# Reordering one pipelined step of a gated attention block: a low part, a small copy, two loads and a filler

**Profile.** The page is one execution under the profiler, slowest core; times in us unless marked ns, Lnnn a source line. Parts: engine busy times, 40 slices in busy tenths (PEclk is TensorE's granted clock), DMA queues, the critical chain, the costliest instruction groups (busy, mean ns, idle before and its releaser), DMA issues.

```text
span 479.5 us, 8151 instructions
## 1 busy us (share of the span) xinstructions
PE 444.7 (93%) x2984; PEld 402.6 (84%) x2984; DVE 402.6 (84%) x751; ACT 238.9 (50%) x372; POOL 273.0 (57%) x245
## 2 busy tenths in 40 slices
PE   7989989799999999799999999799999999999975
PEld 7879889688989988699888898699888887897975
DVE  4998789998878897878968898888959888489987
ACT  3681662563383634636265734726345534538253
POOL 2574852673597447753587726954476534953621
PEclk9999999999999999899999999999999999999999
DMA  8741310303114140311305050221202130011002
GB/s 268 261 131 42 113 45 2 131 2 117 60 46 130 43 136 0 133 44 57 123 1 164 13 176 1 87 89 44 89 1 89 44 124 10 1 46 44 1 1 89
DMA packets 30536, 35.95 MB, mean 75 GB/s; under 512 B 1952, under 2 KB 28064, under 8 KB 30496
## 3 DMA queue, kind: packets, MB, share of 16 engines
q1 hardware_dynamic: 29408, 33.85, 21.6%
q10 hardware_dynamic: 1088, 1.57, 0.9%
HBM read 24.93 MB, written 10.49 MB: 74 GB/s over the span
## 4 chain that ended last, share of the span: by engine, by line
PE 30%; POOL 21%; DVE 20%; issue 20%; ACT 5%; DMA 2%; SPq 0%; DVEq 0%; POOLq 0%; ACTq 0%
PE ps L1474 28%; POOL ek_lo L231 4%; POOL xk_lo L231 3%; DVE y L757 3%; POOL hid_lo L231 2%; POOL emb L495 2%; POOL a_rows L495 2%; DVE hid_lo L903 2%; DVE xk L827 2%; PE ps L1480 2%; DVE emb_lo L654 2%; DVE y L751 1%; DVE ek_sums L690 1%; ACT y L1207 1%; POOL x_beta L495 1%
## 5 line engine op out<-in xcount | busy, mean ns | idle before, releaser
L1474 PE MATMUL ps<-w_hi,hid_hi 128*128 128x256 f32 x288 | 71.7, 287 | 0.8 <-issue 0.5
L1474 PE MATMUL ps<-w_lo,hid_hi 128*128 128x256 f32 x288 | 70.6, 280 | 0.0
L1474 PEld LDWEIGHTS ps<-w_hi,hid_hi 128*128 128x128 f32 x288 | 54.1, 188 | 1.8 <-issue 1.2
L1474 PEld LDWEIGHTS ps<-w_lo,hid_hi 128*128 128x128 f32 x288 | 54.4, 189 | 0.2
L757 DVE RECIPROCAL y<-y 128x512 f32<-128x512 f32 x16 | 53.5, 3347 | 0.3
L1474 PE MATMUL ps<-a_hi,w_hi 128*128 128x512 f32 x128 | 50.8, 396 | 1.2 <-DVE hid_lo L903 1.2
L1474 PE MATMUL ps<-a_hi,w_lo 128*128 128x512 f32 x128 | 50.7, 396 | 0.0
L903 DVE SCALAR_TENSOR_TENSOR hid_lo<-ps,neg_b,hid 128x512 fp32r<-128x512 f32 x60 | 41.6, 735 | 7.2 <-ACT hid L1302 7.2
L1296 ACT ACTIVATE hid_hi<-ps,b 128x512 fp32r<-128x512 f32 x60 | 38.0, 687 | 19.2 <-PE ps L1474 19.2
L231 POOL TENSOR_TENSOR ev_lo<-res,ev_hi 128x1024 fp32r<-128x1024 f32 x8 | 19.0, 2380 | 48.3 <-ACT ev_hi L1235 48.3
L1474 PE MATMUL ps<-w_hi,hid_lo 128*128 128x256 f32 x288 | 41.3, 284 | 3.4 <-DVE hid_lo L903 3.1
(11 more groups left out here) (256 smaller groups left out, 1332.0 us busy)
## 6 DMA issues: line engine op xcount, KB each, us to landing
x_in<-in_x SPq DMA_DIRECT2D x8, 512.0 KB, 4.6
emb<-in_ctx SPq DMA_DIRECT2D x8, 512.0 KB, 3.9
x_beta<-in_x SPq DMA_DIRECT2D x8, 512.0 KB, 4.4
out<-out_sb SPq DMA_DIRECT2D x7, 512.0 KB, 2.9
room<-norm SPq DMA_DIRECT2D x6, 512.0 KB, 2.7
y<-room SPq DMA_DIRECT2D x24, 128.0 KB, 2.9
room<-hid SPq DMA_DIRECT2D x6, 512.0 KB, 2.7
hid<-room SPq DMA_DIRECT2D x24, 128.0 KB, 3.0
```

The costliest lines, as they stand in the source:

```text
L1474: return pe.matmul(o, s, m, start=start, stop=stop, skip_group_check=True)
```

**Timings so far.**

| what | value |
|---|---|
| median of 3 runs | 482.02 us (479.37 to 484.89) |
| the profiled execution's own time | 481.24 us |
| its span in the profile | 479.5 us |
| TensorE matmul (PE) busy | 444.7 us, 93% |
| TensorE weight load (PEld) busy | 402.6 us, 84% |
| VectorE (DVE) busy | 402.6 us, 84% |
| ScalarE (ACT) busy | 238.9 us, 50% |
| GpSimd (POOL) busy | 273.0 us, 57% |
| granted TensorE clock, mean | 0.996 |
| x_in and x_beta loads | 8 each, 512 KB, 4.6 and 4.4 us to landing |
| moves through DRAM (room) | 6 of each kind, writes 2.7 us, reads of 128 KB 2.9 and 3.0 us |

**Task.**

```python
emb = layernorm(x) + ctx
q, k, v = emb @ wq + bq, emb @ wk + bk, emb @ wv + bv
ek, ew = exp(k - max(k)), exp(w - max(w))       # w: pos_bias inside a band of 64, 0 outside
y = sigmoid(q) * (ew @ (ek * v)) / (ew @ ek)
a = layer_norm(y @ wo + bo + emb)
x = x + tanh(g_xattn) * layer_norm(relu(a @ w1 + b1) @ w2 + b2 + a)
n = layernorm(x); n_prev = n moved down by one row
r = sigmoid((mu_r * n + (1 - mu_r) * n_prev) @ W_r.T)
k = (mu_k * n + (1 - mu_k) * n_prev) @ W_k.T
out = x + tanh(g_ffn) * r * (square(relu(k)) @ W_v.T)
```

**Modification.** Six edits. SyncE loads x for the residual of batch i, and x of batch i+3, ahead of the final move of step i, where they stood at the start of the next step. GpSimd makes the low part of y before it adds the output bias to the embedding. The small copy of the key sums into rows goes from VectorE to ScalarE, for the batches of the steps. ScalarE copies the moved tile (`turned_copy`) before the second sums copy (`sums_high(i, 1)`), not behind it. On TensorE the filler `add_hidden(b, 1)` is split: its high part goes ahead of the wait for the low part of the weighted values, its low part stays where all of it was.

```diff
@@ -277,6 +277,9 @@
         def ek_low(eng, n):
             low(eng, by_columns(ek_lo), by_squares(ek_square), by_columns(ek_hi), ek_hi_done, n + 1, ek_lo_done)
 
+        sum_slots = ek_rows.rearrange("p (c k r) -> p c k r", c=DC, k=3)[:, :, :, 0:TT]
+        sum_copies = ek_sums.rearrange("p (c k j) -> p c k j", c=DC, k=1).to_broadcast([P, DC, 3, TT])
+
         def make_emb(eng, n, p):
 
             eng.wait_ge(ctx_landed, 16 * (n + 1))
@@ -446,21 +449,21 @@
                 load_unit(sp, u)
 
             def step(i, p):
-                if has(i - 1):
-                    load_again(i - 1)
-                if has(i + 2):
-                    load_x(i + 2)
                 if has(i + 1):
                     spread_keys(i + 1)
                 if has(i + 2):
                     load_ctx(i + 2, p)
                 if has(i - 2):
                     store(i - 2)
+                load_again(i)
+                if has(i + 3):
+                    load_x(i + 3)
                 if not is_last(i):
                     spread_fin(i - 1)
 
+            load_again(0)
+            load_x(3)
             run_steps(sp, step)
-            load_again(BATCH - 1)
             store(BATCH - 2)
             for h in range(2):
                 sp.wait_ge(out_done, BATCH + h)
@@ -573,9 +576,9 @@
                     delta_of(pool, a)
                     xk_low(pool, a)
                     xr_low(pool, a)
+                y_low(pool, i)
                 if has(d):
                     emb_plus_bo(d, 1 - p)
-                y_low(pool, i)
                 if has(e):
                     stats("head", e)
                 if has(a):
@@ -689,11 +692,10 @@
                     dve.wait_ge(ek_done, DC * n + c + 1)
                     dve.tensor_reduce(tile(ek_sums, c, TT), tile(ek_t, c, T).rearrange("p (j t) -> p j t", j=TT), AX_X,
                                       ALU.add).then_inc(ek_summed, 1)
-                dve.wait_ge(ek_summed, DC * (n + 1))
-                after(dve, sums_done, 2 * n)
-                dve.tensor_copy(ek_rows.rearrange("p (c k r) -> p c k r", c=DC, k=3)[:, :, :, 0:TT],
-                                ek_sums.rearrange("p (c k j) -> p c k j", c=DC, k=1).to_broadcast([P, DC, 3, TT])
-                                ).then_inc(ek_rows_done, 1)
+                if n < FIRST_EK:
+                    dve.wait_ge(ek_summed, DC * (n + 1))
+                    after(dve, sums_done, 2 * n)
+                    dve.tensor_copy(sum_slots, sum_copies).then_inc(ek_rows_done, 1)
 
             def keys_low(n):
 
@@ -1222,6 +1224,12 @@
                     act.wait_ge(ek_landed, keys_moved(n))
                     act.activation(by_columns(ek_hi), by_squares(ek_square), ACT.Copy).then_inc(ek_hi_done, 1)
 
+            def place_sums(n):
+
+                act.wait_ge(ek_summed, DC * (n + 1))
+                act.wait_ge(sums_done, 2 * n)
+                act.activation(sum_slots, sum_copies, ACT.Copy).then_inc(ek_rows_done, 1)
+
             def sums_high(n, part):
 
                 act.wait_ge(sums_done, 2 * n + part + 1)
@@ -1367,12 +1375,13 @@
                 if d == FIRST_EK:
                     act.wait_ge(v_done, d)
                     emb_high(d)
+                if has(a):
+                    turned_copy(a)
                 sums_high(i, 1)
                 if i == 1:
                     unit_high(6)
                     unit_high(7)
                 if has(a):
-                    turned_copy(a)
                     mixed_high(a)
                     mixed_r_high(a)
                     relu_k(a)
@@ -1388,6 +1397,8 @@
                 hidden_high(b, 3)
                 if i == 1:
                     normalise("head", e, x_in)
+                if has(d):
+                    place_sums(d)
                 normalise("mid", i, res)
                 a_high(i)
                 if has(d):
@@ -1684,7 +1695,7 @@
                         last = mm(bank(relu_pair(n, q), b), w_hi[2 + k][:, m * P:(m + 1) * P], tile(a_lo, k, T), False, k == DC - 1)
                 last.then_inc(w1_done, 1)
 
-            def add_hidden(n, q):
+            def add_hidden(n, q, high=True, rest=True):
 
                 _, hi, lo = hid_of(n, q)
 
@@ -1699,11 +1710,14 @@
                     return o
 
                 hi_lo, hi_only = (w_hi, w_lo), (w_hi,)
-                if q == 0:
-                    after(pe, ff_sum_done, DC * n)
-                pe.wait_ge(hid_hi_done, 2 * (NQ * n + q + 1))
-                for a in range(TT):
-                    add(hi_lo, hi, a, False)
+                if high:
+                    if q == 0:
+                        after(pe, ff_sum_done, DC * n)
+                    pe.wait_ge(hid_hi_done, 2 * (NQ * n + q + 1))
+                    for a in range(TT):
+                        add(hi_lo, hi, a, False)
+                if not rest:
+                    return
                 pe.wait_ge(hid_lo_done, 2 * (NQ * n + q + 1))
                 for a in range(TT):
                     last = add(hi_only, lo, a, True)
@@ -1816,7 +1830,8 @@
                     turn_emb(d, 1 - p)
                 pe.wait_ge(ev_hi_done, i + 1)
                 pe.wait_ge(sums_lo_done, 2 * i + 1)
-                weigh(i, 1, 2, ev_hi, ev_lo, ev_lo_done, num_done, lambda: add_hidden(b, 1))
+                weigh(i, 1, 2, ev_hi, ev_lo, ev_lo_done, num_done, lambda: add_hidden(b, 1, high=False),
+                      lambda: add_hidden(b, 1, rest=False))
                 if has(d):
                     keys(d)
                 if has(a):
```

**Effect.** Change in run time: -2.8%.

The kernel after takes 469.32 us (median of 4 runs, 468.55 to 470.67) beside 483.45 us for the kernel before in the same comparison (4 runs, 479.37 to 486.15): a ratio of 0.972, 95% interval 0.964 to 0.980, or 14.1 us less. The profiled execution took 468.55 us, with a span of 466.8 us at a granted clock of 0.996.

The account below looks back on a forecast made before the run. TensorE was taken to bound the steady step, stopping only for late low parts; about 8 us from y's low part and 2.5 us from the split filler, some 10.5 of 482.0 us, gave 471.5 us, range 465 to 479 us.

Parts of the forecast that it names:

- small copy of the key sums: Sums copy in the hidden layer's chain: leaves VectorE for ScalarE, claimed too small to count, no size given.
- the four waits that it averaged to 1.9 us: TensorE's waits for the hidden layer's low part on VectorE, 170 to 396 us: 7.5 us in total.
- Y's low part ahead of the bias: GpSimd's new order makes y's low part 2.4 us earlier: 1.3 us for each of six steps, about 8 us.
- The split filler with the loads: TensorE's high products fill a 0.64 us gap: 5 us, half lost waiting for second mix's low part, 2.5 us stay.
- earlier x loads: Free the queue during the final move, so the mix starts sooner and the filler's loss stays small; no separate size.
- The risk that was named: ScalarE's moved-tile copy delays the sums if the move lands late: 2 us for each of seven steps, kernel 485.5 us.

**Why the prediction was right, and where one step of it was wrong.**

The time was foreseen: 471.5 us with 465 to 479 as the range, and 469.32 us was measured. The way to it was foreseen only in part, and that the sum came so close is partly luck: one term was put at nothing, and another was large enough to stand for both.

**The main cause.** In the kernel before, a copy of 24 elements per partition on VectorE was blocked until a GpSimd instruction of 2.4 us had ended, in some steps: 0.18 us when it was free, 2.43 us when it was not. Behind it stood the hidden layer's low part, and behind that TensorE, which waited 2.87 us in such a step, and after one of two such waits ran at the lower clock for some 4 us, another 1.5 us. With the copy alone moved to ScalarE the kernel took 472.56 us beside 483.49 us, 10.9 of the 14.1 us that the whole change brings. With the copy left on VectorE in its place, but made by a reduction, it took 473.08 us. That the copy waits for GpSimd is shown by these two. It does not make the copy's move indispensable: with all of the change except this move the kernel took 473.01 us, 3.7 us more than with all of it, because the other edits give the blocked chain room.

**The step that failed.** The prediction said of the small copy of the key sums that it leaves VectorE "and is too small to count", and put it at nothing. In the step whose rows it read (226.78 to 280.99 us) the copy took 0.18 us, and TensorE waited 0.59 us. Over the four waits that it averaged to 1.9 us, the waits were 2.87, 0.59, 2.87 and 1.19 us, the long ones where the copy took 2.43 us. The group of this instruction in the trace before (shortest, median, longest, in ns):

```profile
L694 DVE COPY ek_rows<-ek_sums x8: 177/892/2430, 21.8 to 362.6; 128x24 f32<-128x24 f32 x8
```

In the chain of waits, 1.97 us stood between the copy and the low part in the step with the first long copy, under "issue". A busy time that varies by more than ten times for the same shape was the sign that was passed over.

**Y's low part ahead of the bias** on GpSimd was forecast at 8 us. Alone it brings 7.5 us (476.0 us), so the sum looked right. But it brings them by giving the same blocked chain 2.4 us of room: with the copy already on ScalarE it adds 0.4 us (472.21 beside 472.56 us, less than the runs scatter), and undone in the kernel after it costs 1.0 us (470.28 us, in another comparison). It makes steady steps 0.3 to 0.6 us shorter and the first one 2.2 us longer (49.52 beside 47.30 us). The reason in the first step: in the kernel before, the bias filled idle time of GpSimd at 70.15 us, and now it stands behind y's low part, where VectorE splits a weight with both inputs in SBUF. That makes the low part of the hidden layer late, TensorE waits for it (2.95 us in the kernel after), and the clock falls behind the wait there too, as the spacing of 0.21 us from 94.22 us on shows. VectorE in that step with the copy alone moved and with both edits, then GpSimd with both:

```profile
85.32 0.68 DVE L739 TENSOR_TENSOR w_lo<-out_sb,w_hi 128x512 fp32r<-128x512 f32 x1
```

```profile
83.32 2.90 DVE L739 TENSOR_TENSOR w_lo<-out_sb,w_hi 128x512 fp32r<-128x512 f32 x1
```

```profile
82.28 3.40 POOL L498 TENSOR_TENSOR emb<-emb,bo_rows 128x1024 f32<-128x1024 f32 x1
```

The same operation takes 0.68 us or 2.90 us; the long one ends at 86.22 us, 0.54 us behind the end of the bias (85.68 us).

**The split filler with the loads** (TensorE's high products of the hidden layer ahead of the wait for the weighted values' low part) was forecast to leave 2.5 us of 5, since half would come back as a wait for the second mix's low part. Measured, 2.9 us: 472.21 us with y's low part first and the copy on ScalarE, 469.32 us with all, in two different comparisons; the profiled steady steps shrink from 53.24 to 52.58 us, while the first one grows from 49.52 to 50.65 us. TensorE no longer waits 0.84 us per step for the weighted values' low part, and waits 0.20 us for the second mix's low part, in each steady step (the kernel before had this wait in one step only, the one that the prediction read). That little comes back is not the filler's doing. With y's low part first and the copy on ScalarE, GpSimd finished the second mix's low part 17.15 us behind ScalarE's first sums copy; in the kernel after it finishes at 16.64 us, because the first mix ends sooner. Had it stayed at 17.15 us, TensorE would wait about 0.7 us there (an estimate: 0.20 us and the 0.51 us between the two ends), and nearly all of the 0.84 us would come back, not half.

The prediction had earlier x loads let the mix start sooner. They are out of its way in the queue: SyncE issues them 6.7 us ahead of the final move instead of just behind it. But the first mix starts no sooner, 7.16 us behind the sums copy beside 7.19 us, since VectorE's own chain leads up to it. It ends sooner.

SyncE, the queue of the kernel before and of the kernel after (start us, us of issue):

```profile
226.01 1.96 SPq L410 DMA_DIRECT2D hid<-room  x4
228.02 0.42 SPq L399 DMA_DIRECT2D x_beta<-in_x  x1
228.49 0.50 SPq L390 DMA_DIRECT2D x_in<-in_x  x1
```

```profile
264.73 0.37 SPq L402 DMA_DIRECT2D x_beta<-in_x  x1
265.15 0.51 SPq L393 DMA_DIRECT2D x_in<-in_x  x1
271.43 0.34 SPq L409 DMA_DIRECT2D room<-hid  x1
274.12 1.75 SPq L413 DMA_DIRECT2D hid<-room  x4
```

The first mix, before and after, then GpSimd's difference that runs beside it:

```profile
233.97 2.18 DVE L827 SCALAR_TENSOR_TENSOR xk<-out_sb,vec,xn_t 128x512 f32<-128x512 f32 x2
```

```profile
229.45 1.41 DVE L829 SCALAR_TENSOR_TENSOR xk<-out_sb,vec,xn_t 128x512 f32<-128x512 f32 x2
```

```profile
232.91 2.03 POOL L295 TENSOR_TENSOR out_sb<-xn_t 128x512 f32<-128x512 f32 x2 [2.34 <-ACT xn_t L1246]
```

```profile
227.57 2.03 POOL L298 TENSOR_TENSOR out_sb<-xn_t 128x512 f32<-128x512 f32 x2 [1.47 <-ACT xn_t L1254]
```

It is 0.77 us shorter here, and 0.29 us in the usual steady step (1.70 us before). All its operations in the kernel before and after (count, shortest, median and longest in ns):

```profile
L827 DVE SCALAR_TENSOR_TENSOR xk<-out_sb,vec,xn_t x14: 737/746/1511, 122.7 to 445.6; 128x512 f32<-128x512 f32 x14
```

```profile
L829 DVE SCALAR_TENSOR_TENSOR xk<-out_sb,vec,xn_t x14: 743/744/746, 124.3 to 432.9; 128x512 f32<-128x512 f32 x14
```

So the mix too was held up beside GpSimd, by up to 0.77 us, and in the kernel after it never is, because the difference is made earlier: ScalarE copies the moved tile 3.8 to 4.5 us behind its first sums copy in the steady steps, as soon as the move lands, where it did so at 4.85 to 5.35 us, mostly right behind its second sums copy. The order on ScalarE, which the prediction named only as a risk, has a part in this beside the loads. Loads, moved tile's copy and filler were not run one by one, so how much each of them brings stays open.

**The risk that was named**, that the moved tile's copy ahead of the sums copy on ScalarE makes TensorE wait for the sums, did not come about: the sums copy starts right behind it (227.89 us) and TensorE does not wait for the sums in any steady step. The low part of the sums comes from VectorE, which is in its reciprocal until 228.36 us in any case.

**What to carry to other kernels.**

When the same instruction with the same shape shows very different busy times, look at what the other engines do at its end before you take the shortest one as its cost: here a VectorE copy from SBUF to SBUF of 24 elements per partition cost as much as the 2.4 us GpSimd instruction beside it. Try such a copy on ScalarE (472.56 us here), or as an operation that was not blocked, such as the reduction (473.08 us), above all where TensorE waits further down. Two edits that shorten one chain of waits did not add up: 7.5 and 10.9 us alone gave 11.3 us together.

**What the runs showed of the hardware.**

- A VectorE copy, SBUF to SBUF, of 24 float32 elements per partition took 0.18 us when free and up to 2.45 us beside a GpSimd operation of 2.4 us. A reduction with the same input and output took 0.178 to 0.181 us in all eight cases beside the same GpSimd operations, and ScalarE's copy 0.205 to 0.227 us.
- A start within 0.02 us of the change from one GpSimd instruction to the next went either way: blocked at 194.97, 306.63 and (with y's low part first) 195.79 us, free at 141.25 and 252.92 us. The kernel before scattered over 475.7 to 486.2 us, the kernel with the copy moved over 471.0 to 472.7 us. Whether the scatter comes from these near-ties is not shown: with y's low part first and the copy still on VectorE, the four runs lay within 0.6 us.
- After a stop of 2.87 us TensorE's granted clock was 1.00 once and 0.61 over the next 4.4 us once. It fell as well after one of 2.95 us (0.65 over the next 4.1 us, kernel after) and one of 2.32 us (0.63 over 4.4 us, with y's low part first and the copy on ScalarE).
- VectorE's subtraction of two SBUF tiles (512 elements per partition) took 2.90 us instead of 0.68 us beside GpSimd's addition, and its multiply-and-add of two SBUF tiles (the first mix) up to 1.51 us instead of 0.74 us beside GpSimd's difference.
